# Output products moved ahead of the last weighted products, and one weight rounding moved from GpSimd to ScalarE, in a gated cross-attention kernel

### What does this kernel compute?

```python
x = x + tanh(g_xattn[0]) * L0_xattn(layernorm(x), ctx, Wq, Wk, Wv, Wo)   # 32 heads of 128
x = x + tanh(g_ffn[0])   * L0_ffn(layernorm(x), ...)                     # base weights and 8 mixed adapters
x = x + tanh(g_xattn[1]) * L1_xattn(layernorm(x), ctx, Wq, Wk, Wv, Wo)   # 16 heads of 96
x = x + tanh(g_ffn[1])   * L1_ffn(layernorm(x), ...)                     # one of 8 experts for each row
x = x + tanh(g_xattn[2]) * L2_xattn(layernorm(x), ctx, ctx, Wq, Wk, Wv, Wo)
...
# an attention, with the context and the rows themselves as keys:
q = latents @ Wq; k = concat(ctx, latents) @ Wk; v = concat(ctx, latents) @ Wv
out = softmax(q @ k.T * scale) @ v
return out.reshape(b, q_len, heads * hd) @ Wo
```

### Which lines change?

- The jobs of the last two heads' output products for row blocks 0 and 1 run in step `items + 3`, ahead of the last two weighted products, and ahead of them the first of the two heads' parts of row blocks 2 and 3. Only the second head's parts of row blocks 2 and 3 are left behind the last weighted products. The result banks are 1, 5, 2, 3, and TensorE waits for the last item's low half before it writes the score banks.
- VectorE takes the variances of row blocks 0 and 1 before it rounds the last pair.
- ScalarE rounds the third attention's query weights before it rounds the last pair of the second attention; GpSimd did it before the powers of the norm.
- GpSimd rounds the key and value weights, and takes their remainder, after those powers.

```diff
--- before.py
+++ after.py
@@ -112,10 +112,12 @@
                 last[at].append(("q", h + 1, 0))
                 last[at + 1].append(("Q", h + 1, 0))
             if h % 2 == 0:
-                self.tail = [("O", h, 1), ("O", h, 2), ("O", h, 3)]
+                if h == heads - 2:
+                    inner[self.items + 3] += [("O", h, 0), ("O", h, 1)]
+                    self.tail = [("O", h, 2), ("O", h, 3)]
+                    continue
                 for at, r in ((12, 0), (13, 1), (14, 2), (15, 3)):
-                    if h < heads - 2 or r < 1:
-                        last[n + at].append(("O", h, r))
+                    last[n + at].append(("O", h, r))
         for jobs in last:
             if any(j[0] == "Q" for j in jobs):
                 jobs.sort(key=lambda j: j[0] == "V")
@@ -134,7 +136,7 @@
             self.bank["K", 0, 1] = 5
         for c, b in ((0, 6), (1, 5), (3, 6)):
             self.bank["V", 0, c] = b
-        for r, b in enumerate((1, 2, 3, 5)):
+        for r, b in enumerate((1, 5, 2, 3)):
             self.bank["O", heads - 2, r] = b
         self.pv_bank = [(6, 5)[q % 2] for q in range(self.pairs - 1)] + [0]
 
@@ -755,10 +757,6 @@
                     layer_norm()
                     g.wait_ge(sem("rows_ready"), RT if A is A0 else 3 * RT)
 
-            if A is A1:
-                att_wait(g, A, "scores", A.items)
-                att2_split_pool(g, l2wkv, l2wkv_raw, "l2_wkv", 1)
-                att2_split_hi_pool(g, l2wq, l2wq_raw, "l2_wq")
 
         def query_tile(A, h):
 
@@ -933,6 +931,10 @@
                     scores(n)
                 if n == 1:
                     value_scale_spread(0)
+                if n == A.items + 3:
+                    wait("low", low_done(A, A.items - 1, 2))
+                    for what in A.tail:
+                        output(what, A.heads - 2)
                 for what in inner:
                     job_in_turn(what)
                 if n >= LAG:
@@ -945,10 +947,7 @@
                     job_in_turn(what)
                 if n == 0:
                     value_scale_turned(0)
-            job(A.tail[0])
-            for what in A.tail[1:]:
-                output(what, A.heads - 2)
-            for what in A.tail[1:]:
+            for what in A.tail:
                 output(what, A.heads - 1).then_inc(sem("att_w_full"), 1)
 
         def projected(A, what, part):
@@ -1032,6 +1031,8 @@
                 for what in inner:
                     job(what)
                 ended = end
+            if A is A1:
+                att2_query_weights_act(a)
             outputs(A.pairs - 1)
 
         def att_dve(v, A, gate):
@@ -1214,26 +1215,25 @@
                         scale_weights(A.scale_at[n, part], part)
                     if (n, part) in A.step_at:
                         step_of_weights(A.step_at[n, part], part)
+            s = 1 if A is A0 else 3
+
+            def variance(r):
+                ln_row_variance(v, s, r, sem("att_w"), A.before["w"] + A.place["O", A.heads - 2, r])
+
+            variance(0)
+            variance(1)
             outputs(A.pairs - 1)
-            for what in ended:
-                job(what)
-
-            s = 1 if A is A0 else 3
             v.wait_ge(sem("w3_done"), 4 * A.stored)
-            for r in range(RT):
-                what = ("O", A.heads - 2, r)
-                if what in A.tail:
-                    job(what)
-                if A is A1:
-                    ln_row_dve(v, s, r, sem("att_w"), A.before["w"] + A.place[what])
-                else:
-                    ln_row_variance(v, s, r, sem("att_w"), A.before["w"] + A.place[what])
-                    if r:
-                        ln_row_out(v, s, r - 1)
-                    if r >= 2:
-                        turn_dve(v, 1, [r - 2], "rows_lo")
-                    if r == RT - 1:
-                        ln_row_out(v, s, r)
+            ln_row_out(v, s, 0)
+            ln_row_out(v, s, 1)
+            job(A.tail[0])
+            variance(2)
+            job(A.tail[1])
+            variance(3)
+            ln_row_out(v, s, 2)
+            if A is A0:
+                turn_dve(v, 1, range(2), "rows_lo")
+            ln_row_out(v, s, 3)
 
 
         def mlp0_early_sp(sp):
@@ -1447,25 +1447,26 @@
             else:
                 sp.dma_start(to[:, k], given[:, k]).then_inc(sem(name), 16)
 
-        def att2_split_hi_pool(g, w, given, name):
-            g.wait_ge(sem(name), 16 * KT if name == "l2_wq" else 16)
-            nc.gpsimd.tensor_tensor(w[:, HI], given[:], one[:].unsqueeze(2).to_broadcast(given.shape),
-                                    ALU.mult).then_inc(sem("l2_w_hi"), 1)
+        def att2_query_weights_act(a):
+            a.wait_ge(sem("l2_wq"), 16 * KT)
+            nc.scalar.activation(l2wq[:, HI], l2wq_raw[:], ACT.Copy).then_inc(sem("l2_w_hi"), 1)
 
         def att2_split_lo_pool(g, w, given, n):
             g.wait_ge(sem("l2_w_hi"), n)
             nc.gpsimd.tensor_tensor(w[:, LO], given[:], w[:, HI].bitcast(F32), ALU.subtract).then_inc(sem("l2_w_lo"), 1)
 
-        def att2_split_pool(g, w, given, name, n):
-            att2_split_hi_pool(g, w, given, name)
-            att2_split_lo_pool(g, w, given, n)
-
         def att2_sp(sp):
             sp.wait_ge(sem("l2_qrow_full"), RT)
             sp.dma_start(xTf[:], t["l2_wo"].rearrange("(k p) n -> p k n", p=P)).then_inc(sem("l2_wo"), 16)
 
         def att2_pool(g):
 
+            att_wait(g, A1, "scores", A1.items)
+            g.wait_ge(sem("l2_wkv"), 16)
+            g.wait_ge(sem("l2_w_hi"), 1)
+            nc.gpsimd.tensor_tensor(l2wkv[:, HI], l2wkv_raw[:], one[:].unsqueeze(2).to_broadcast(l2wkv_raw.shape),
+                                    ALU.mult).then_inc(sem("l2_w_hi"), 1)
+            att2_split_lo_pool(g, l2wkv, l2wkv_raw, 2)
             g.wait_ge(sem("rows_ready"), 4 * RT)
             nc.gpsimd.memset(qrow[:].rearrange("p r c (a n) -> p (r c) a n", a=2)[:, :, :, L2K:64],
                              0.0).then_inc(sem("l2_pads"), 1)
@@ -1478,7 +1479,7 @@
             nc.gpsimd.memset(vaug[:].rearrange("p t c n -> p (t c) n")[:, :, L2D:L2D + 1],
                              1.0).then_inc(sem("l2_pads"), 1)
             g.wait_ge(sem("f1_wh"), RT)
-            att2_split_lo_pool(g, l2wq, l2wq_raw, 2)
+            att2_split_lo_pool(g, l2wq, l2wq_raw, 1)
 
         def l2wo_lo(k):
```

### Where does the old version spend its time?

One profiled execution on the slowest core, in us unless ns is written; L12 is line 12 of the kernel. 1 busy time (PEld: TensorE's weight loads), 2 busy tenths in 40 slices (PEclk: granted clock), 3 DMA queues, 4 the chain that ended last, 5 costly groups with the idle time before them and its releaser, 6 DMA issues.

```text
span 1260.2 us, 19440 instructions
## 1 busy us (share of the span) xinstructions
PE 1188.4 (94%) x7154; PEld 930.3 (74%) x7154; DVE 910.1 (72%) x1748; ACT 637.7 (51%) x1046; POOL 517.0 (41%) x385
## 2 busy tenths in 40 slices
PE   6999999999999998999989999998899998999986
PEld 5878888878888877777878889887775444777733
DVE  6689788886798798864677976897557773442287
ACT  3566556654566555631365644665146777232252
POOL 5126365635245477535242624234634002265211
PEclk9999999999999999989999999999999999999999
DMA  5588879865699696840376956879131000672000
GB/s 192 106 158 163 168 141 182 180 134 116 132 153 194 123 179 128 165 126 22 72 163 110 212 106 120 154 133 179 39 124 24 1 2 1 166 168 76 1 1 34
DMA packets 356237, 146.39 MB, mean 116 GB/s; under 512 B 327792, under 2 KB 334096, under 8 KB 356144
## 3 DMA queue, kind: packets, MB, share of 16 engines
q1 hardware_dynamic: 356144, 145.15, 55.2%
HBM read 57.17 MB, written 5.37 MB: 50 GB/s over the span
## 4 chain that ended last, share of the span: by engine, by line
PE 46%; DVE 12%; POOL 2%; issue 2%; ACT 2%; DMA 1%; SPq 0%; DVEq 0%; POOLq 0%; ACTq 0%
PE ps L876 6%; PE ps L2018 5%; PE ps L904 4%; PE ps L843 4%; PE ps L1584 3%; PE ps L1610 3%; DVE rows_and_turned L1152 3%; PE ps L828 2%; DVE p L1166 2%; PE ps L2031 2%; PE ps L819 2%; PE ps L805 2%; PE ps L1566 1%; PE ps L1595 1%; PE ps L1285 1%
## 5 line engine op out<-in xcount | busy, mean ns | idle before, releaser
L1000 ACT ACTIVATE ps<-ps,rows_and_turned 128x768 f32<-128x768 f32 x192 | 168.0, 875 | 203.3 <-DVE rows_and_turned L1152 203.3
L876 PE MATMUL ps<-kT,qT 128*128 128x512 f32 (+3 forms) x1152 | 239.2, 343 | 24.9 <-DVE p L1166 23.4
L876 PEld LDWEIGHTS ps<-kT,qT 128*128 128x128 f32 (+1 forms) x1152 | 199.0, 189 | 80.9 <-DVE p L1166 26.7
L1008 ACT ACTIVATE p<-ps,rows_and_turned 128x768 f16<-128x768 f32 x192 | 173.1, 901 | 123.7 <-ACT ps L1000 113.9
L904 PE MATMUL ps<-pT,vv 128*128 128x256 f16 (+1 forms) x1728 | 226.6, 278 | 6.5 <-issue 6.5
L1152 DVE TENSOR_REDUCE rows_and_turned<-ps 128x1 f32<-128x768 f32 x192 | 183.3, 954 | 57.5 <-PE ps L876 55.9
L1166 DVE SCALAR_TENSOR_TENSOR p<-ps,rows_and_turned,p 128x768 f16<-128x768 f32 (+2 forms) x256 | 201.6, 809 | 2.4 <-ACT p L1008 2.4
L904 PEld LDWEIGHTS ps<-pT,vv 128*128 128x128 f16 (+1 forms) x1728 | 170.2, 108 | 28.0 <-issue 10.0
L828 PE MATMUL ps<-xT,wq 128*128 128x512 f32 x528 | 144.3, 409 | 0.0
L737 POOL TENSOR_TENSOR wo<-raw,one 128x512 fp32r<-128x512 f32 (+1 forms) x48 | 50.2, 1046 | 221.0 <-PE ps L843 197.4
L1942 POOL TENSOR_TENSOR f2w<-f2raw,f2w 128x1024 fp32r<-128x1024 f32 (+2 forms) x33 | 52.6, 1622 | 149.2 <-ACT f2w L2062 149.2
(11 more groups left out here) (277 smaller groups left out, 1913.1 us busy)
## 6 DMA issues: line engine op xcount, KB each, us to landing
raw<-in_l_wq SPq DMA_DIRECT2D x44, 256.0 KB, 3.4
f2raw<-in_f_w SPq DMA_DIRECT2D x11, 776.0 KB, 4.6
rows_and_turned<-in_m_w SPq DMA_DIRECT2D x11, 768.0 KB, 5.5
raw<-in_l_wo SPq DMA_DIRECT2D x32, 256.0 KB, 3.3
pT<-p SPq DMA_TRANSPOSE x192, 3.7
raw<-in_l_wo SPq DMA_DIRECT2D x16, 192.0 KB, 3.4
w3gu<-rows_and_turned SPq DMA_DIRECT2D x11, 256.0 KB, 2.9
ctxraw<-in_ctxT SPq DMA_DIRECT2D x2, 1024.0 KB, 7.5
```

The costliest lines, as they stand in the source:

```text
L876: last = nc.tensor.matmul(sc[:, lo:hi], query(A, h, qp)[:, r * P:(r + 1) * P], keys(A, h // A.g)[0:hd, kp, b, lo:hi], start=(qp, kp) == PA ...
L1000: nc.scalar.activation(score_banks(n), score_banks(n), ACT.Exp, bias=nmax[:, n % 32:n % 32 + 1], accum_out=rsum[:, n % 32:n % 32 + 1]).the ...
L1008: nc.scalar.activation(p16[:, n % 3, HI], score_banks(n), ACT.Copy, scale=rden[:, n % 32:n % 32 + 1]).then_inc(sem("att_half"), 1)
```

### How fast was the old version?

| what | value |
|---|---|
| time, median of 3 runs | 1258.44 us (1256.41 to 1261.29) |
| profiled execution | 1261.87 us, its span 1260.2 us |
| PE busy | 1188.4 us (94%) |
| DVE busy | 910.1 us (72%) |
| ACT busy | 637.7 us (51%) |
| POOL busy | 517.0 us (41%) |
| chain that ended last | PE 46%, DVE 12%, POOL 2%, issue 2%, ACT 2%, DMA 1% |
| end of the first attention | from about 538 to 557 us |
| end of the second attention | from about 873 to 903 us |
| POOL, rounding and remainder of l2wkv (L1452, L1457) | 1.90 and 2.41 us |
| POOL, rounding and remainder of l2wq (L1452, L1457) | 3.60 and 4.53 us |

### What was expected?

TensorE was taken to bound both attentions' ends, by when it idles and at which clock. Savings of 4.4 us at the first and 2.2 us at the second sum to 6.6 us: 1252.0 us, range 1248.5 to 1255.5.

### Faster or slower?

Run time stayed within half a per cent, down by 0.38%.

The kernel with the change takes 1253.80 us (median of 6 runs, 1251.10 to 1255.10); the kernel before took 1258.58 us (median of 6) beside it. The ratio is 0.9962 with a 95% interval of 0.9944 to 0.9979: between 2.6 and 7.0 us faster. In a second comparison, with the same program, it was 0.9948 (0.9924 to 0.9971): 1253.30 us (median of 9) beside 1260.11 us (median of 14), between 3.7 and 9.6 us faster. The profiled execution took 1255.1 us, its span is 1253.4 us.

A forecast was written before the change was run, and what follows sets the result against it.

The forecast's parts named there:

- First end, the waits: First attention's end: moved products 4.2 us, weighted 2.0, new wait 1.5, last six 1.4; 9.1 us instead of 13.5.
- First end, the clock: First attention's end: 4.4 us saved, more than the idle time itself because the clock stays up.
- Second end, which product is last: Second attention's end: the products with the key and value weights start near 900.9 instead of 903.1 us, 2.2 us saved.
- Second end, the clock: Second attention's end: TensorE's wait comes before the moved products, the clock is already back; the new wait adds about 1.4 us.
- Second end, the last row of the norm: Second attention's end: the last normalised row, written at 899.8 us, comes about 3 us earlier.
- The rival: GpSimd holds up the fifth norm more and the clock falls in the new waits: about 1266 us; slower given 0.04.

### Why was the prediction right, and which of its terms stay open?

The change moves 18 of 24 output products into TensorE's last wait at the first attention's end, does the same at the second, and takes a 3.6 us rounding on GpSimd from ahead of the layer norm. It was forecast to save 6.6 us (1252.0 us). It took 1253.8 us, 4.8 us less than before (2.6 to 7.0), inside the range of 1248.5 to 1255.5; in the second comparison 1253.3 us, 6.8 us less (3.7 to 9.6). Both intervals hold the 6.6 us.

**The main cause.** Less waiting at two places. At the first end a TensorE wait of 3.1 us became one of 1.3 us: 1.8 us. At the second end the first product with the key and value weights starts 20.9 instead of 23.4 us after the weighted products: 2.5 us (19.6 us, and so 3.8 us, in the second trace of the change). With the mean clock and the chip held equal the whole change saves 4.2 ± 0.8 us. With only the first end reordered it saves 1.3 ± 0.8, with only the roundings moved 1.9 ± 0.7; the waits' 1.8 and 2.5 us lie in these intervals.

**First end, the waits: right.** Forecast were 4.2 us for the moved products, 2.0 for the weighted ones, a new wait of 1.5 and 1.4 for the last six, 9.1 us in all. The trace has 4.30 us, about 2, 1.30 and 1.62 us, 9.19 us in all.

**First end, the clock: seen at its place, its worth not settled.** The forecast took 2.8 of its 4.4 us from the clock, because behind the old wait the weighted products ran at 0.50 (1.2 GHz) for 4 us and the output products at 0.84 for 6.4 us. In the traces this came true: none taken with the wait filled, by real products (4 traces) or by unread ones (2 traces), had a lower clock there. With real products the time from the last scores to the feed-forward stage's first base product was 17.8 to 17.9 us instead of 22.2. But the trace of before was a heavy draw: another trace with the old order lost one piece of about 1.7 us behind the same wait, not two, and took 21.0 us. The forecast charged both pieces to every execution.

Nor does a clock kept up at one place show in the median by itself. The old order with 13 unread products in the wait had the full clock there in both of its traces, yet took 1259.0 us beside 1257.6 us, with a mean clock of 0.9918 beside 0.9932 on the same chip; in one of its traces two such pieces lay at the second attention's end. The full change had 0.9939 beside 0.9911 on its chip, about 2 us by the fitted slope of 0.62 us of time for each us of clock lost, and the kernel with only the first end reordered 0.9953 beside 0.9932. But with both ends reordered and the roundings left on GpSimd it was 0.9937, and with only the roundings moved and the wait left open 0.9936, both beside 0.9932. So a part of the gain goes with a higher clock, and whether it belongs to the change or to the draw stays open.

The Trainium skill, "TensorE: Matmul & The Clock Gate", section "What's actually happening", says that the gate follows how busy the engine has recently been, and that the point at which the clock changes depends on the phase at which the work meets it, so that the same kernel differs from run to run. The traces agree: waits of 3.0 and 3.2 us at the second end with the same code were followed by clock 0.56 in one trace of the full change and by 1.00 in the other.

**Second end, which product is last: right.** GpSimd's rounding and remainder of the key and value weights, now behind the fourth power, were forecast to hold the next products until 2.2 us earlier than before; measured were 2.5 us. With the roundings moved alone, in the old order of products, the same stretch takes 20.8 us; with the new order and the roundings left it takes 23.5 us. The move is the whole of it. The new wait of 1.3 us that the order brings costs next to nothing: 20.9 us with it, 20.8 us without.

**Second end, the clock: a term put at nothing.** The forecast said only that the clock is back by the output products. In the old order of this end a lower clock behind the wait cost nothing: with it and without it the norm's first power started 14.0 us behind the weighted products (23.4 and 23.7 us to the key and value products), because GpSimd's roundings, which start when the key and value weights have landed, set the time. With these out of the way it costs 1.3 us: 20.9 us in the trace with the lower clock, 19.6 us in the one without. The nearness of 2.5 to 2.2 us is so partly luck of the trace: with the clock up the gain there was 3.8 us.

**Second end, the last row of the norm: missed, without effect.** It was to be written about 3 us earlier, and was 2.1 us earlier, counted from the weighted products. VectorE's scaling of it took 2.11 us, not the 0.55 of the kernel before, where GpSimd was idle; it began 0.06 us after GpSimd's rounding of 1.89 us. So it held up the router's products until 894.85 us, where GpSimd's remainder, ending at 894.71, would have held the products behind them to nearly the same time.

The Trainium skill, "SBUF — State Buffer", section "SBUF: two separate sides", says that VectorE and GpSimd share one pair of ports as an exclusive lock, held for a whole instruction, against VectorE's operations in a 2-port mode or with two inputs in SBUF. The three traces with the move agree: in each the scaling took 2.11 us, where GpSimd's instruction beside it took 1.89 us and the scaling by itself takes 0.55 us. Not every operation of VectorE is held up: the variance's first step took 0.69 us beside GpSimd's remainder in the kernel before, and 0.69 us without it. It fits a wait for GpSimd's instruction to end; that was not tried in a run of its own.

**The rival did not occur.** It was that GpSimd's longer row of work would hold up the fifth norm, and that the clock would fall in the new waits, so that the change would lose. GpSimd does not hold that norm up: its remainder of the query weights ends at 902.8 us, when that norm's first variance has been ready for 0.3 us, and the norm's first transposes start 13.9 us behind the first product with the key and value weights, as before. Neither of the two new waits of 1.3 us was followed by a lower clock in a trace of the full change.

### What carries over to other kernels?

Price a wait by its length first, and add the clock only as a chance: one trace tells where the clock fell in that execution, not what it costs on average. If a filled wait is credited with clock, ask for the mean clock of several executions beside their times, and compare on the same chip: the medians of the unchanged program lay 2.5 us apart on two chips here, and about half of that was left at equal clock. And look at an in-order engine for long work standing ahead of a short operation that others wait for: moving it paid with either order of the products. What such long work covered comes to light when it goes: here a lower clock on TensorE, worth 1.3 us.

### What did the hardware show that was not expected?

- The clock's cost comes in pieces of about 1.7 us of a busy TensorE. Eight traces hold three to seven such pieces each, most at the same handful of places, and the same program differs from trace to trace: the full change lost 8.1 us in one and 5.0 us in the other, the old order with unread products 4.6 and 8.0 us.
- A wait of 1.4 us was followed by a lower clock in one trace (0.51 at 730 to 732 us) and by 1.00 in another with the same work around it, so a short wait is no safe one.
- The same lower clock behind the same wait cost nothing in the second end's old order (the norm's first power came 14.0 us later with it and without it) and 1.3 us in the kernel after (20.9 and 19.6 us to the key and value products).
- A scaling of one 128x512 block on VectorE grew from 0.55 to 2.11 us by starting together with a GpSimd instruction of 1.89 us.
